# Layer two's group gathers stand one batch further forward in GpSimd's order

## Chip, core and metric

One core of one Trainium2 chip runs the whole program. The metric is the device time of one launch in microseconds; three runs of the kernel before gave 3247.24, 3247.81 and 3248.17 us, so its median is 3247.81 us.

## What is computed

The reference is a graph block over 6,250 nodes of 256 features and 106,250 edges that are sorted by destination. Its parts, cut to what matters here:

```python
xn = layernorm(x)
# graph attention, two layers: 8 heads x 64, then 1 head x 256
e     = leaky_relu(el[src] + er[dst], 0.2)
ex    = exp(e - segment_max(e, dst)[dst])
out   = segment_sum(ex / segment_sum(ex, dst)[dst] * feat[src], dst)
x = x + gnn(xn) + mix(xn)          # mix: linear attention
# eight experts for every node, weighed by one gate
w = softmax(h @ Wr + br)
h = relu(bn(h @ W1[e])); h = relu(bn(h @ W2[e])); y += w[:, e] * (h @ Wo[e] + bo[e])
x = x + experts(layernorm(x))
```

## The kernel before

A program for one core, with every engine's order written out by hand. Passes follow one another: nodes, index, edge pass of layer one, hidden features, edge pass of layer two. Only the last one is touched.

**Layer two's edge pass** (`edge_pass`, lines 1424 to 1663) walks over the edges in 52 batches n = 0 to 51 of 16 steps j = 0 to 15. Below, (n, j) is step j of batch n. Each step handles 128 edges, one to a partition. Four batches make one of the 13 groups g = 0 to 12, and a group's edges cover the edges of 4 blocks of 121 nodes.

- GpSimd (POOL) fetches the feature row of each edge's source, one indirect DMA for a step (line 1514, "row gather"). Three batches of buffers stand ready (`L2.buffers` is 3), so the row gather of (n, j) waits until VectorE has done step (n-3, j).
- VectorE (DVE) makes the softmax terms of a batch in `head` (lines 1562 to 1584; called for batch n+1 at step 14 of batch n, since `L2.ahead` is 14; it waits for all 16 row gathers of batch n+1), and then adds up one step after another (lines 1607 and 1624). ScalarE (ACT) scales the rows (line 1647).
- SyncE (SP) stores eight sums at a time (line 1487). The sum over lanes of a group, its "tails", is made by `Tails` when the group is over: `vector_join` at step (4g+4, 12) and stores at lines 1309 and 1311, which count up `tails.out`.

**The experts** (`Experts`, from line 1826) lie beside these batches on TensorE (PE). Their input needs the sums of the nodes of a group, which are read back by **eight group gathers** (line 1957: for each of 4 blocks one from the stored sums and one from the stored tails). The first of them waits for the stores of the group, for its tails' stores and for the turn of group g-1 on PE (lines 1950 to 1953).

- DVE uses what they fetch in `below` (line 2033) at step (4g+6, 3), and goes on with `shares`, four `join` and `spread` in the same batch, and `norm` (line 2083) at (4g+7, 5).
- PE turns the result (`turn`, line 2265) and starts expert 0 of the group (`first_layer`, line 2225). The eight experts then take two to a batch in batches 4g+8 to 4g+11; DVE adds the result of expert 2 at (4g+10, 1) and (4g+10, 2), and that of expert 3 at (4g+10, 8) and (4g+10, 9) (`add_result`, line 2013). PE may be one expert ahead of these additions (line 2247).
- ACT empties PE's banks between the layers (`keep`, line 2160).

Where POOL issues the group gathers is set by `Experts.pool`, which the row loop calls behind each row gather, and `Experts.pool_last` behind the last one.

Of the kernel before, what the change touches and what calls it, by code (L numbers as in the profile page):

```python
# [21 lines left out]
Q = 13  # L22
PB = NB // Q
J = T // Q
CAP = P * J
KB = NB // Q
# [109 lines left out]
def node_pass(nc, a, k):  # L136
    with Scope(nc, "na") as s:
# [72 lines left out]
        @block.gpsimd  # L210
        def _(pool):
            nc.gpsimd.iota(io_i[:, :], [[1, P]], base=0, channel_multiplier=0).then_inc(iota_made, 1)
            nc.gpsimd.iota(iop_i[:, :], [[0, 1]], base=0, channel_multiplier=1).then_inc(iota_made, 1)
            nc.gpsimd.memset(blank[:, :], 0.0).then_inc(blanked, 1)
            pieces = flat_dst.rearrange("(c w) -> c w", w=SW)
            for n in range(NB):
                pool.wait_ge(piece_ready, n + 1)
                wait(pool, within_ready, n - 3)
                nc.gpsimd.indirect_dma_start(out=found[:, n % 4, :], out_offset=None, in_=pieces,  # L219
                                             in_offset=bass.IndirectOffsetOnAxis(ap=piece[:, n:n + 1], axis=0)  # L220
                                             ).then_inc(found_in[n % 4], 16)
# [187 lines left out]
def scatter_starts(nc, k, pool, starts, width, ready, done):  # L409

    for n in range(NB):
        wait(pool, ready, n + 1 if ready else 0)
        nc.gpsimd.indirect_dma_start(
            out=starts, out_offset=bass.IndirectOffsetOnAxis(ap=k.index[:, 0, n:n + 1], axis=0),
            in_=k.er[:, n, 0:width], in_offset=None, bounds_check=P * T - 1, oob_is_err=False).then_inc(done, 16)
# [425 lines left out]
class Mixing:  # L841
# [265 lines left out]
    def pool(self, pool, n, j):  # L1107
        pass

    def pool_last(self, pool):  # L1110
        self.tails.gather(pool, Q - 1)
# [714 lines left out]
class Experts:  # L1826
# [133 lines left out]
                                     ).then_inc(self.rows_in[i], 16)  # L1960

    def pool(self, pool, n, j):
        if n % PB == 0 and n >= 2 * PB and j < 2 * KB:
            self.gather(pool, n // PB - 2, j // 2, j % 2)

    def pool_last(self, pool):
        for g in (Q - 2, Q - 1):
            for i in range(KB):
                for j in range(2):
                    self.gather(pool, g, i, j)  # L1970


    def vector_first(self, dve):
# [445 lines left out]
```

## Time and profile before

| | |
|---|---|
| median of the runs | 3247.81 us |
| span of the profiled execution | 3526.7 us |
| first row gather of layer two | 1884.11 us |
| group gathers, first and last | 2068.76 and 3379.01 us |
| PE, DVE, ACT, POOL busy over the span | 61%, 65%, 54%, 61% |

The record of the profiled execution has its span and no time beside it. The span is 278.9 us (8.6%) above the median of the runs without a profile, so times of the profile are not times of the runs. Shares over the whole span average over passes with different limits; what matters here is the part from 1884 us on, and within it the entry up to about 2165 us, in which PE has next to nothing to do, and the long stretch behind it.

### The profile page before, as it was taken

Reading aid. Unit: us, or ns where it says so; the run is one execution under the profiler, and the core shown is the slowest. Engines: PE = TensorE matmul, PEld = TensorE weight load, DVE = VectorE, ACT = ScalarE, POOL = GpSimd, SP = SyncE. Lnnn points to the kernel's source line nnn. Section 1 sums busy time; section 2 is a strip of 40 time slices with the busy share of each in tenths; the row PEclk is TensorE's granted clock in tenths of the full one; section 3 lists DMA queues with packets and bytes.
Section 4 is the critical chain, followed back from the end, with each engine's and each line's share of the span. In section 5 each row is a group of like instructions: output and inputs, shape, how many; then the busy total and the mean of one; then the engine's idle time right before and its main releaser. Section 6 shows DMA issues by size and latency. Waiting matters only on the chain. (4 is left out here: it accounts for less than half of the span.)

```text
span 3526.7 us, 33756 instructions
## 1 busy us (share of the span) xinstructions
PE 2158.3 (61%) x7294; PEld 1353.6 (38%) x7294; DVE 2302.8 (65%) x5558; ACT 1906.1 (54%) x6229; POOL 2134.4 (61%) x2028
## 2 busy tenths in 40 slices
PE   6700455555544454544581006888898888888999
PEld 5600333333333332333361003544454444554565
DVE  7882788888988888888563235655466554665631
ACT  3300778787867667766462224544455444554532
POOL 3337677777767777764475666666666666666200
PEclk9855566666755555555796557989898998989999
DMA  6413899999989999998544465555565555555310
GB/s 230 122 21 103 312 338 345 341 348 337 374 330 364 369 345 358 364 348 318 156 127 116 151 226 186 163 167 177 177 190 160 171 173 174 188 171 169 136 33 12
DMA packets 244661, 783.82 MB, mean 222 GB/s; under 512 B 70282, under 2 KB 118253, under 8 KB 217801
## 3 DMA queue, kind: packets, MB, share of 16 engines
q0 software_dynamic: 127664, 369.53, 33.2%
q1 hardware_dynamic: 86715, 391.15, 29.1%
q10 hardware_dynamic: 30078, 20.99, 2.4%
q8 instruction: 59, 0.97, 0.1%
q14 instruction: 145, 1.19, 0.1%
HBM read 404.26 MB, written 378.13 MB: 222 GB/s over the span
## 5 line engine op out<-in xcount | busy, mean ns | idle before, releaser
L1514 POOL DMA_INDIRECT e_rows<-scratch_table,k_src x1664 | 1742.9, 1047 | 816.0 <-issue 400.3
L1624 DVE SCALAR_TENSOR_TENSOR e_ring<-e_ring,k_same,e_rows 128x520 f32<-128x520 f32 (+1 forms) x1560 | 967.6, 620 | 505.0 <-ACT e_rows L1647 179.0
L1647 ACT ACTIVATE e_rows<-e_rows 128x64 f32<-128x64 f32 (+1 forms) x4160 | 1196.9, 371 | 36.4 <-issue 24.9
L2251 PE MATMUL e_p_y<-e_wfo,e_h 128*121 128x256 f32 x1664 | 418.3, 407 | 116.4 <-DVE e_y L2013 67.6
L2251 PEld LDWEIGHTS e_p_y<-e_wfo,e_h 128*121 128x121 f32 x1664 | 325.8, 198 | 224.9 <-issue 128.5
L2225 PE MATMUL e_p_a<-e_xt,e_wf 128*128 128x484 f32 x832 | 387.4, 611 | 10.2 <-ACT e_h L2160 6.5
L2160 ACT ACTIVATE e_h<-e_p_a,e_shift,e_scale 128x484 f32<-128x484 f32 x208 | 151.9, 749 | 435.0 <-remote 282.5
L2237 PE MATMUL e_p_b<-e_h,e_wf 128*128 128x484 f32 x832 | 362.6, 578 | 13.8 <-ACT e_h L2160 11.5
L2013 DVE SCALAR_TENSOR_TENSOR e_y<-e_p_y,e_w,e_y 121x256 f32<-121x256 f32 x416 | 181.0, 476 | 248.5 <-PE e_p_y L2251 101.1
L1017 PE MATMUL e_p_kv<-e_wkv,nd_feat 128*121 128x512 f32 x208 | 190.0, 1066 | 107.2 <-DVE nd_feat L922 73.5
L1593 DVE TENSOR_TENSOR e_rows<-e_rows,e_shared 128x4096 f32<-128x4096 f32 x52 | 229.7, 4416 | 22.5 <-issue 8.9
L2160 ACT ACTIVATE e_h<-e_p_b,e_shift,e_scale 128x484 f32<-128x484 f32 x208 | 152.3, 749 | 164.8 <-PE e_p_b L2237 76.3
L2225 PEld LDWEIGHTS e_p_a<-e_xt,e_wf 128*128 128x128 f32 x832 | 168.6, 206 | 179.6 <-issue 161.2
L2237 PEld LDWEIGHTS e_p_b<-e_h,e_wf 128*128 128x128 f32 x832 | 154.2, 192 | 183.9 <-issue 173.7
L1053 PE MATMUL e_p_q<-k_ident,e_low 121*128 121x121 f32 x104 | 32.4, 410 | 305.6 <-DVE e_low L948 282.5
L1031 PE MATMUL e_p_c<-e_vext,e_kphi 121*128 121x129 f32 x208 | 63.0, 397 | 163.4 <-ACT e_low L984 99.5
L1639 ACT ACTIVATE e_wr<-e_d 128x8 f32<-128x8 f32 (+1 forms) x104 | 21.2, 204 | 212.6 <-issue 69.0
L1053 PEld LDWEIGHTS e_p_q<-k_ident,e_low 121*128 121x128 f32 x104 | 14.8, 198 | 311.1 <-DVE e_low L948 286.8
L1017 PEld LDWEIGHTS e_p_kv<-e_wkv,nd_feat 128*121 128x121 f32 x208 | 58.0, 309 | 175.3 <-issue 92.9
L1173 PE MATMUL e_p_x<-k_ident,e_fin 128*8 128x128 f32 (+1 forms) x26 | 8.1, 311 | 189.3 <-ACT e_fin L1168 189.3
L219 POOL DMA_INDIRECT na_found<-in_dst,na_piece x52 | 54.8, 1054 | 94.5 <-DVE na_piece L271 94.5
L1031 PEld LDWEIGHTS e_p_c<-e_vext,e_kphi 121*128 121x128 f32 x208 | 45.1, 268 | 172.0 <-ACT e_low L984 107.0
(438 smaller groups left out, 3569.4 us busy)
## 6 DMA issues: line engine op xcount, KB each, us to landing
scratch_rows_a<-e_ring SPq DMA_DIRECT2D x104, 2112.0 KB
scratch_sums<-e_ring SPq DMA_DIRECT2D x104, 1032.0 KB
e_rows<-scratch_table,k_src POOLq DMA_INDIRECT x1664
scratch_table<-na_frow ACTq DMA_DIRECT2D x52, 245.8 KB
scratch_table<-hi_frow ACTq DMA_DIRECT2D x52, 124.8 KB
na_x<-in_x SPq DMA_DIRECT2D x13, 484.0 KB
e_wkv<-in_x SPq DMA_DIRECT2D x52, 121.0 KB
scratch_res<-e_wkv SPq DMA_DIRECT2D x52, 121.0 KB
```

Source lines behind the costliest of these rows:

```text
L219: nc.gpsimd.indirect_dma_start(out=found[:, n % 4, :], out_offset=None, in_=pieces, in_offset=bass.IndirectOffsetOnAxis(ap=piece[:, n:n + ...
L1017: nc.tensor.matmul(self.p_kv[0:BK, :], self.k.feat[:, t, kt, :], self.wkv[:, kt, :], start=kt == 0, stop=kt == 1)
L1031: last = nc.tensor.matmul(self.p_c[:, m * (P + 1):(m + 1) * (P + 1)], part[0:BK, m * P:(m + 1) * P], self.vext[:, m, :], start=False, stop ...
L1514: nc.gpsimd.indirect_dma_start(out=rows[:, n % B, g, :], out_offset=None, in_=table, in_offset=bass.IndirectOffsetOnAxis(ap=k.src[:, n * G ...
L1593: c(nc.vector.tensor_tensor(v, v, broad(share(b)[:, AH:H, 1:G1].rearrange("p h j -> p j h"), dim), ALU.mult))
L1624: nc.vector.scalar_tensor_tensor(ring[:, i, j - c0, 0:W + H], prev, k.same[:, n * G + j:n * G + j + 1], rows[:, rb, j, 0:W + H], ALU.mult, ...
L1647: last = nc.scalar.activation(rows[:, rb, j, at], rows[:, rb, j, at], ACT.Copy, scale=rows[:, rb, j, W + h:W + h + 1])
L2013: last = nc.vector.scalar_tensor_tensor(y, self.p_y[bank][0:BK, i % 2 * D:(i % 2 + 1) * D], self.w[:, i, e:e + 1], y, ALU.mult, ALU.add)
L2160: self.nc.scalar.activation(h[:, e % 2, mt, :], p[mt][:, 0:GN], ACT.Relu, bias=self.shift[:, layer, 2 * e + mt:2 * e + mt + 1], scale=self ...
L2225: last = nc.tensor.matmul(self.p_a[mt][:, 0:GN], self.wf1[:, e, kt, mt * P:(mt + 1) * P], self.xt[:, kt, :], start=kt == 0, stop=kt == 1)
L2237: last = nc.tensor.matmul(self.p_b[mt][:, 0:GN], self.wf2[:, e, kt, mt * P:(mt + 1) * P], self.h1[:, e % 2, kt, :], start=kt == 0, stop=kt ...
L2251: last = nc.tensor.matmul(self.p_y[bank][0:BK, i * D:(i + 1) * D], self.h2[:, e % 2, kt, v:v + BK], self.wfo[:, e, kt, :], start=kt == 0, ...
```

## The change

For g up to 10 the eight group gathers of group g stand behind the first eight row gathers of batch 4g+7 rather than of batch 4g+8. Those of group 11 stand in batch 51 rather than behind the last row gather. Those of group 12 stay at the end. Their waits are unchanged, and so are all other engines.

```diff
     def pool(self, pool, n, j):
-        if n % PB == 0 and n >= 2 * PB and j < 2 * KB:
-            self.gather(pool, n // PB - 2, j // 2, j % 2)
+        if n % PB == PB - 1 and n >= 2 * PB - 1 and j < 2 * KB:
+            self.gather(pool, n // PB - 1, j // 2, j % 2)
 
     def pool_last(self, pool):
-        for g in (Q - 2, Q - 1):
-            for i in range(KB):
-                for j in range(2):
-                    self.gather(pool, g, i, j)
+        for i in range(KB):
+            for j in range(2):
+                self.gather(pool, Q - 1, i, j)
```

POOL's order at the first group, before: the block begins at the small gather of step (5, 8) (line 1499), and 41 row gathers follow, the last of them that of (8, 0).

```order
L1499 DMA e_er<-scratch_er,k_dst 128x8
L1514 DMA e_rows<-scratch_table,k_src 128x264 x41
L1957 DMA e_grow<-scratch_sums,e_index 121x258
L1514 DMA e_rows<-scratch_table,k_src 128x264
L1957 DMA e_grow<-scratch_tails_b,e_index 121x258
```

The same place now: 25 row gathers, the last of them that of (7, 0).

```order
L1499 DMA e_er<-scratch_er,k_dst 128x8
L1514 DMA e_rows<-scratch_table,k_src 128x264 x25
L1957 DMA e_grow<-scratch_sums,e_index 121x258
L1514 DMA e_rows<-scratch_table,k_src 128x264
L1957 DMA e_grow<-scratch_tails_b,e_index 121x258
```

So 16 row gathers that stood ahead of group 0's first gather stand behind it.

POOL's order at its end, before: behind the last group gather of group 10 stand 56 row gathers and then, without a row gather between, groups 11 and 12 (the first two of their 16 gathers are shown).

```order
L1957 DMA e_grow<-scratch_tails_b,e_index 121x258
L1514 DMA e_rows<-scratch_table,k_src 128x264 x56
L1957 DMA e_grow<-scratch_sums,e_index 121x258
L1957 DMA e_grow<-scratch_tails_b,e_index 121x258
L1957 DMA e_grow<-scratch_sums,e_index 121x258
```

The same end now (from the last row gather between those of group 11):

```order
L1957 DMA e_grow<-scratch_sums,e_index 121x258
L1514 DMA e_rows<-scratch_table,k_src 128x264
L1957 DMA e_grow<-scratch_tails_b,e_index 121x258
L1514 DMA e_rows<-scratch_table,k_src 128x264 x8
L1957 DMA e_grow<-scratch_sums,e_index 121x258
```

The last eight row gathers now stand behind group 11.

## Rows read from the trace of the kernel before

**Rows 1.** The page: the span, and busy time of each engine.

```profile
span 3526.7 us, 33756 instructions
PE 2158.3 (61%) x7294; PEld 1353.6 (38%) x7294; DVE 2302.8 (65%) x5558; ACT 1906.1 (54%) x6229; POOL 2134.4 (61%) x2028
```

**Rows 2.** Stretches of layer two: start:end, length, busy us, granted clock, DMA, GB/s.

```profile
1884.00:2021.00 137.00, 0.00 (x0) 0.00 (x0) 38.39 (x130) 23.29 (x65) 95.09 (x98) 0.50 0.49 148
2021.00:2032.00 11.00, 0.00 (x0) 0.00 (x0) 9.20 (x26) 6.46 (x18) 8.56 (x9) 0.50 0.93 302
2165.00:3380.00 1215.00, 1040.27 (x3262) 613.26 (x3261) 692.06 (x2110) 612.06 (x1364) 747.68 (x752) 0.91 0.54 169
```

**Rows 3.** PE's timeline at the entry: start, length, what, idle before.

```profile
2050.95 1.23 PE L1253 MATMUL e_p_w<-e_cr,e_sel 128*128 128x258 f32 x2 [4.31 <-issue]
2129.12 1.04 PE L2265 MATMUL e_p_w<-k_ident,e_grow 121*128 121x121 f32 x4 [76.94 <-DVE e_grow L2083]
```

**Rows 4.** POOL's timeline at the entry: (0, 15), (2, 0), (3, 0).

```profile
1904.10 0.94 POOL L1514 DMA_INDIRECT e_rows<-scratch_table,k_src  x1 [0.30 <-issue]
...
1927.14 0.95 POOL L1514 DMA_INDIRECT e_rows<-scratch_table,k_src  x1 [0.30 <-issue]
...
1947.38 0.98 POOL L1514 DMA_INDIRECT e_rows<-scratch_table,k_src  x1 [0.30 <-issue]
```

**Rows 5.** DVE's timeline: the first head, and batch 3 from its second step on.

```profile
1908.06 0.18 DVE L1565 TENSOR_TENSOR e_z<-e_rows,e_er 128x16 f32<-128x16 f32 x1 [2.71 <-issue]
...
2022.06 7.71 DVE L1624 SCALAR_TENSOR_TENSOR e_ring<-e_ring,k_same,e_rows 128x257 f32<-128x257 f32 x13
2029.69 0.17 DVE L1565 TENSOR_TENSOR e_z<-e_rows,e_er 128x16 f32<-128x16 f32 x1
...
2030.84 0.17 DVE L1584 TENSOR_TENSOR e_d<-e_eext,e_mext 128x16 f32<-128x16 f32 x1
```

**Rows 6.** DVE's timeline: the head of batch 5, its waits among them.

```profile
2052.86 0.17 DVE L1565 TENSOR_TENSOR e_z<-e_rows,e_er 128x16 f32<-128x16 f32 x1
...
2057.98 0.18 DVE L1572 SCALAR_TENSOR_TENSOR e_eext<-e_z 128x16 f32<-128x16 f32 x1 [4.81 <-issue]
...
2062.96 0.17 DVE L1584 TENSOR_TENSOR e_d<-e_eext,e_mext 128x16 f32<-128x16 f32 x1
```

**Rows 7.** POOL's timeline: (8, 0), first and last gather of group 0.

```profile
2067.26 1.20 POOL L1514 DMA_INDIRECT e_rows<-scratch_table,k_src  x1 [0.30 <-DVE e_ring L1624]
2068.76 1.04 POOL L1957 DMA_INDIRECT e_grow<-scratch_sums,e_index  x1 [0.30 <-issue]
...
2087.07 1.04 POOL L1957 DMA_INDIRECT e_grow<-scratch_tails_b,e_index  x1 [0.30 <-issue]
```

**Rows 8.** DVE's timeline: the use of group 0's gathers.

```profile
2093.87 0.49 DVE L1624 SCALAR_TENSOR_TENSOR e_ring<-e_ring,k_same,e_rows 128x257 f32<-128x257 f32 x1 [2.23 <-issue]
2094.27 0.16 DVE L2033 TENSOR_TENSOR e_gm<-e_grow 121x4 f32<-121x4 f32 x1
```

**Rows 9.** Group 4: POOL at (23, 0), group gathers, last row gather without a pause.

```profile
2485.59 0.94 POOL L1514 DMA_INDIRECT e_rows<-scratch_table,k_src  x1 [1.35 <-DVE e_ring L1607]
...
2510.45 1.03 POOL L1957 DMA_INDIRECT e_grow<-scratch_sums,e_index  x1 [0.30 <-issue]
...
2528.94 1.03 POOL L1957 DMA_INDIRECT e_grow<-scratch_tails_b,e_index  x1 [0.30 <-issue]
...
2541.54 0.94 POOL L1514 DMA_INDIRECT e_rows<-scratch_table,k_src  x1 [0.30 <-issue]
```

**Rows 10.** SP's timeline: the stores of group 4's tails.

```profile
2500.93 0.29 SPq L1311 DMA_DIRECT2D scratch_tails_b<-e_cr  x1
```

**Rows 11.** ACT's and DVE's timelines at group 4: the pause, and the gathers' use.

```profile
2546.15 1.40 ACT L2160 ACTIVATE e_h<-e_p_a,e_shift,e_scale 128x484 f32<-128x484 f32 x2 [18.00 <-remote]
2547.33 0.16 DVE L2033 TENSOR_TENSOR e_gm<-e_grow 121x4 f32<-121x4 f32 x1
```

**Rows 12.** PE's timeline: expert 4 of two groups that follow each other.

```profile
2449.04 3.62 PE L2251 MATMUL e_p_y<-e_wfo,e_h 128*121 128x256 f32 x16
...
2558.99 3.62 PE L2251 MATMUL e_p_y<-e_wfo,e_h 128*121 128x256 f32 x16
```

**Rows 13.** POOL by line, from 1884 to 3380 us: busy, mean ns, idle before.

```profile
L1514 POOL DMA_INDIRECT e_rows<-scratch_table,k_src x832 | 819.1, 984 | 442.2 <-issue 221.1 <-DVE e_ring L1624 201.8 <-DVE e_ring L1607 16.9
L1957 POOL DMA_INDIRECT e_grow<-scratch_tails_b,e_index x52 | 54.6, 1051 | 15.9 <-issue 15.9
```

**Rows 14.** One stretch with PE at work: DVE 14.56, POOL 14.83 us busy.

```profile
2120.00:2140.00 20.00, 10.17 (x34) 6.27 (x35) 14.56 (x50) 9.97 (x25) 14.83 (x16) 0.57 0.64 209
```

## The prediction

> **What bounds the kernel now.** I read the page first for the span [rows 1], then layer two in stretches [rows 2]. From 2165 us on PE is busy 1040 of 1215 us: the experts bound this long stretch. Ahead of it, in the entry, PE does almost nothing: it stands idle for 76.94 us until the normed rows of group 0 arrive [rows 3]. So group 0 is the one group whose gathers can set when PE's long run begins; later groups only have to be in time. The question is who sets the pace of the entry.
>
> POOL's row gathers there follow each other every 1.25 us, 16 of them from 1927.14 to 1947.38, that is 20.2 us to a batch [rows 4]. DVE can do a batch without experts in 11 us, as batch 3 shows: 13 additions in 7.71 us and a head that takes from 2029.69 to 2031.01, or 1.3 us [rows 2, 5]. Yet in the profiled execution most entry batches took more than 30 us: the head of batch 5 took from 2052.86 to 2063.13, 10.3 us for the same instructions, 4.81 us of it one wait for DVE's own instruction just before it [rows 6]. In this execution DVE was thus behind POOL, and POOL waited for free buffers: what released (8, 0) was DVE [rows 7]. Group 0's last gather was issued at 2087.07 and DVE reached its use at 2094.27, straight behind an addition at 2093.87 [rows 7, 8]. A fetch takes about 4.0 us from issue to use (the last row gather of batch 0 at 1904.10, the first head at 1908.06) [rows 4, 5], so the data was there at about 2091 and nothing was waited for, by some 3 us.
>
> Taken at its word the profile says: no wait on these gathers, so no gain. But its span is 3526.7 us against a median of 3247.8: the runs are 279 us shorter. That time must be in waits that the runs don't have, since an engine's instructions don't shrink. The late self-waits of the entry are such waits. So is a pause once in nearly every group, of which ACT's 18.00 us in group 4 is one [rows 11]; eleven of about 16 us would be 176 us, an estimate from that row, and the entry's would be most of the rest. I take it that the runs have neither.
>
> The Trainium skill, in "NOTIFIC — the notification-queue block" (Interfaces), says that the block which writes trace records holds up its producers when an internal FIFO fills, and that this can stall an engine. By that rule the pauses are the profile's own; without it they would stay in the runs, and the result would be the first rival's. No row shows a record being written; the 279 us agree with it.
>
> **The change part by part.** No work is added or removed: 8 x 13 group gathers and 832 row gathers before and after, and no other engine's order moves.
>
> *Group 0, the entry.* Without the self-waits DVE needs 11 us a batch and POOL 20.2 us, so DVE runs at POOL's heels: `head(n)` waits for the last row gather of batch n. At (6, 3) DVE asks for group 0, whose gathers stood among the rows of batch 8, two batches ahead of what DVE needs by then. POOL's time for that place is G(3, 0) = 1947.4 plus 5 batches of 20.2 plus one small gather of 1.25, or 2050; 16 interleaved issues of 18.3 + 1.0 (2068.76 to 2087.07 and its length [rows 7]) and 4.0 for the fetch give about 2074. DVE would be there at about 2036: batch 6's rows are issued by 2030 + 4, then the rest of a batch. It waits 38 us. Now the gathers stand one batch earlier: 2054. The difference is 16 row gathers, **20.2 us**. Their own waits are no bar: the tails of group 0 are joined at (4, 12), which DVE passes at about 2000 to 2010, and POOL comes to (7, 0) at 2030.
>
> *What takes some of it back.* Batch 7's last eight rows now stand behind the gathers, by 8 x 1.34 = 10.7 us, so head(7) and batch 8's start aren't earlier by the full 20.2 but by about 14. It is the next group that decides: DVE at (10, 3) asks for group 1, in POOL's order 16 row gathers earlier than before; POOL still comes last there (2074 before and 2054 now, each plus 64 x 1.25, 8 x 1.34 and 1.3, so 2166 and 2146), while by PE's pace DVE would be there at 2145 and 2131 (start 24 us behind group 0's gathers before, 14 us earlier now; then four experts of 94/8 us, below). PE, at most one expert ahead, waits for the addition of expert 3 behind it. From there PE paces: 109.95 us from expert 4 to expert 4 in the profile [rows 12], less the pause of 16, is 94; POOL needs 64 x 1.25 + 8 x 1.34 + 1.3 = 92. PE's whole chain lies 20 us earlier, up to the end: **-20 us**. If POOL is a bit slower than PE (its mean of 984 ns and 0.30 between make 64 x 1.284 + 8 x 1.35 + 1.3 = 94.3 [rows 13]), POOL paces all groups, its last row gather comes when it came, and only group 11's move of 8 row gathers counts, 10 us. I keep 20 as the term and 10 as its weak end.
>
> *Groups 1 to 11.* POOL now comes to the gathers when DVE is at (4g+4, 0), but the tails are joined at (4g+4, 12). In group 4 POOL was at (23, 0) at 2485.59 and the tails were issued at 2500.93; with 2 us to land [an estimate between 0 and the 4.0 above] POOL is held for about 16 us [rows 9, 10]. Behind it in POOL's queue stand the rows of batch 23 and all later ones. What covers it: POOL was far ahead, and behind the hold it needs 23 issues, about 30 us, for batch 23, whose head comes two batches later, about 47 us. The group's own gathers then go out from 2503 rather than 2510.45, 7 us earlier, and they were not waited for (2547.33 against a last issue at 2528.94 [rows 9, 11]). Price 0; if the cover is gone, what the hold exceeds it by. Bounds: up to 3 us won in each group where DVE waited unseen at (4g+6, 3), mostly hidden beneath PE; up to 2 us lost.
>
> *The end.* The last eight row gathers move behind group 11, 10.7 us later; their head is at step (50, 14), two batches on. Group 12's stay. Price 0.
>
> Sum: 3247.8 - 20 = **3228 us**, or 3506 against the profile's own span, if that execution had the entry of the runs.
>
> **The rivals.** *The entry's self-waits are real* (no gain): then DVE is behind POOL as in the profile, group 0's gathers had 3 us to spare, and moving them changes nothing: 3248, at most 3 us either way. For it: the profile shows nothing else. Against: 279 us. The Trainium skill's "SBUF — State Buffer" (Who interferes with whom) has a rule for such real waits: VectorE and GpSimd exclude each other at a shared port pair. By it DVE is slow wherever POOL issues without pause, and the time stays 3248. The trace speaks against it: from 2120 to 2140 POOL was as busy (14.83 of 20) and DVE did 14.56 us of work [rows 14], where the entry gave 38 of 137 [rows 2].
>
> *POOL's run without a pause grows* (slower). The pause in group 4 came while POOL had issued from 2485.59 to 2541.54 with hardly a gap, 56 us [rows 9], and ended with ACT at 2546.15. Held for the tails and then late, POOL issues all 72 gathers of a group in one run of 92 us. If the pauses are in the runs too and grow with the run's length, 18 becomes 29, +11 us in eleven groups: 3370. If the hold starves DVE only, by 1 to 2 us a group, 3260. It decides from where POOL's lead is under about 23 issues when it reaches (4g+7, 0).
>
> *POOL paces to the end* (a smaller gain): 3238, part of the forecast.
>
> **How the numbers follow.** About 0.2%, 6.5 us, is what a measurement tells from no change. Forecast with its weak end 0.52, no gain 0.33, slower 0.15. The range reaches from 3212 (20 plus what unseen waits, 1.5 us in eleven groups, would give) to 3256, which takes in no gain and a small loss and leaves out the long-run rival. The forecast's own range is 3212 to 3240.
>
> **What would show it.** Right: in the changed profile the first group gather stands one batch earlier on POOL, and POOL shows one long wait for the tails' store in each group; DVE reaches L2033 of group 0 with no wait, and L2083 and PE's first L2265 earlier if the profile's self-waits let it. Since that profile carries its own waits, its span may not show the 20 us; the runs must. Wrong: runs within 6 us (entry not at POOL's pace), or row waits at L1565 and a PE idle time before L2251 that grew (the hold is not covered).

## The result and the profile after

| | median us (range, runs) | to before, 95% interval |
|---|---|---|
| before | 3247.24 (3246.28 to 3248.17, 5) | 1 |
| changed | 3234.02 (3231.66 to 3234.93, 5) | 0.996, 0.9947 to 0.9972 |

The change makes the kernel 13.2 us faster (9 to 17 by the interval). 3228 had been forecast, that is a gain of 20 us.

The page of the changed kernel: span, busy time by engine, and PE's and POOL's rows of the table of 40 slices (busy tenths).

```profile
span 3229.8 us, 33756 instructions
PE 2092.9 (65%) x7294; PEld 1328.0 (41%) x7294; DVE 2306.6 (71%) x5558; ACT 1898.3 (59%) x6229; POOL 2129.3 (66%) x2028
PE   6900455655545555445558201899999999999999
POOL 2417777777777777777457677777777777777310
```

From the 27th slice to the 37th PE shows nines and POOL sevens; the text below comes back to this. The span is 4 us under the runs' median. The profiled execution of before had a span 279 us above its runs [rows 1], so 3526.7 less 3229.8 is no gain, and the two can't be compared. So the kernel before was profiled once more (e1 below: span 3244.8, run 3246.7), and all that follows is read against that trace. Line 2033 of before is line 2032 of the changed kernel.

**Where the time went.** DVE's timeline of before, e1: the use of the group gathers of groups 0, 1, 4, 10 and 11 (start, length, idle time before it and what ended it).

```profile
2003.58 0.19 DVE L2033 TENSOR_TENSOR e_gm<-e_grow 121x4 f32<-121x4 f32 x1 [33.12 <-DMA e_grow<-scratch_tails_b,e_index]
2097.60 0.17 DVE L2033 TENSOR_TENSOR e_gm<-e_grow 121x4 f32<-121x4 f32 x1 [20.44 <-DMA e_grow<-scratch_tails_b,e_index]
2379.53 0.17 DVE L2033 TENSOR_TENSOR e_gm<-e_grow 121x4 f32<-121x4 f32 x1 [9.19 <-DMA e_grow<-scratch_tails_b,e_index]
2944.44 0.22 DVE L2033 TENSOR_TENSOR e_gm<-e_grow 121x4 f32<-121x4 f32 x1 [7.87 <-DMA e_grow<-scratch_tails_b,e_index]
3029.01 0.16 DVE L2033 TENSOR_TENSOR e_gm<-e_grow 121x4 f32<-121x4 f32 x1
```

The same five of the changed kernel, where [rows 8] and [rows 11] showed none of these waits.

```profile
1984.07 0.17 DVE L2032 TENSOR_TENSOR e_gm<-e_grow 121x4 f32<-121x4 f32 x1 [13.29 <-DMA e_grow<-scratch_tails_b,e_index]
2078.42 0.23 DVE L2032 TENSOR_TENSOR e_gm<-e_grow 121x4 f32<-121x4 f32 x1 [15.63 <-DMA e_grow<-scratch_tails_b,e_index]
2360.84 0.17 DVE L2032 TENSOR_TENSOR e_gm<-e_grow 121x4 f32<-121x4 f32 x1 [9.18 <-DMA e_grow<-scratch_tails_b,e_index]
2923.70 0.17 DVE L2032 TENSOR_TENSOR e_gm<-e_grow 121x4 f32<-121x4 f32 x1 [8.90 <-DMA e_grow<-scratch_tails_b,e_index]
3016.27 0.16 DVE L2032 TENSOR_TENSOR e_gm<-e_grow 121x4 f32<-121x4 f32 x1 [7.00 <-DMA e_grow<-scratch_tails_b,e_index]
```

Two things stand in these ten rows. First, DVE waits for its gathers not only in the entry but in every group from 0 to 10, before and after. From group 0 to group 10 it is 94.1 us a group before ((2944.44 - 2003.58) / 10) and 94.0 after: what DVE waits for sets this pace. Second, all uses up to group 10 come some 20 us earlier, and that of group 11 only 13: before it wasn't waited for, 84.6 us behind group 10's; now it waits 7.0 us and comes 92.6 us behind.

What sets the pace is POOL's queue. The stretch of e1 from the use of group 0 to that of group 10 (length, then busy us and count of PE, PEld, DVE, ACT, POOL; clock; DMA share; GB/s):

```profile
2003.00:2944.00 941.00, 855.77 (x2827) 513.46 (x2828) 625.25 (x1908) 550.40 (x1238) 718.57 (x731) 0.96 0.66 205
```

PE is busy 91% of it and POOL 76%. But POOL's 731 gathers take 0.98 us each with 0.30 us between two of them, together 936 of the 941 us: its queue is full. This is also how the groups look on POOL's timeline of the changed kernel, at group 4: the row gather of (23, 0), with which [rows 9] begin and behind which the group's gathers now stand, the first three that follow, the last group gather and the next row gather.

```profile
2337.71 0.95 POOL L1514 DMA_INDIRECT e_rows<-scratch_table,k_src  x1 [0.30 <-DVE e_ring L1624]
2338.96 1.03 POOL L1957 DMA_INDIRECT e_grow<-scratch_sums,e_index  x1 [0.30 <-issue]
2340.30 0.94 POOL L1514 DMA_INDIRECT e_rows<-scratch_table,k_src  x1 [0.30 <-issue]
2341.55 1.03 POOL L1957 DMA_INDIRECT e_grow<-scratch_tails_b,e_index  x1 [0.30 <-issue]
...
2357.16 1.04 POOL L1957 DMA_INDIRECT e_grow<-scratch_tails_b,e_index  x1 [0.30 <-issue]
2358.50 0.94 POOL L1514 DMA_INDIRECT e_rows<-scratch_table,k_src  x1 [0.30 <-issue]
```

The group's last gather goes out at 2357.16, the use starts at 2360.84: 3.7 us. The Trainium skill, in "Perfetto Trace Analysis" (Identifying the Most-Contended Engine), takes the engine with the highest occupancy for the bottleneck, but judges TensorE by other measures than its matmuls' busy share, one of them the busy share of its weight loads. In this stretch the weight loads were busy 55% (513 of 941 us), DVE 66% and ACT 58%, so POOL's 76% comes first, and the trace agrees.

Is it the issuing on POOL that takes this time, or transfers that pile up behind it? The trace of e1 has a place that tells. POOL waited 63.59 us for the tails of group 12 and then issued the eight gathers of that group with none of its gathers under way any more. They cost it the same, 1.02 us each and 0.30 us between (the first two of them):

```profile
3088.25 1.02 POOL L1957 DMA_INDIRECT e_grow<-scratch_sums,e_index  x1 [63.59 <-DMA scratch_tails_b<-e_tl]
3089.58 1.02 POOL L1957 DMA_INDIRECT e_grow<-scratch_tails_b,e_index  x1 [0.30 <-issue]
```

So it is the issuing. The chain of waits of the changed kernel names POOL at the last wait, that of group 11:

```profile
3009.97 1.03 POOL e_grow L1957
3011.01 0.30 issue
3011.32 0.95 POOL e_rows L1514
3012.57 3.58 DMA e_grow<-scratch_tails_b,e_index
```

Nothing held POOL in this: SP had stored group 4's tails at 2323.94, 15 us before POOL asked for them, as its timeline shows.

```profile
2323.94 0.29 SPq L1311 DMA_DIRECT2D scratch_tails_b<-e_cr  x1
```

### The profile page after: what moved, and what is told of

The parts are those of the page before. It is cut to its first block and busy times, and to the rows that moved or that the text cites. A ratio compares the mean times of both kernels' runs of the same rounds, so it can differ in the third digit from the quotient of the medians.

```text
span 3229.8 us, 33756 instructions
## 1 busy us (share of the span) xinstructions
PE 2092.9 (65%) x7294; PEld 1328.0 (41%) x7294; DVE 2306.6 (71%) x5558; ACT 1898.3 (59%) x6229; POOL 2129.3 (66%) x2028
## 5 line engine op out<-in xcount | busy, mean ns | idle before, releaser
L2250 PE MATMUL e_p_y<-e_wfo,e_h 128*121 128x256 f32 x1664 | 400.2, 396 | 56.8 <-DVE e_y L2012 56.8
L2250 PEld LDWEIGHTS e_p_y<-e_wfo,e_h 128*121 128x121 f32 x1664 | 318.0, 193 | 157.5 <-issue 69.9
L2224 PE MATMUL e_p_a<-e_xt,e_wf 128*128 128x484 f32 x832 | 357.7, 573 | 0.7 <-ACT e_xt L2174 0.7
L1017 PE MATMUL e_p_kv<-e_wkv,nd_feat 128*121 128x512 f32 x208 | 188.3, 1059 | 112.3 <-DVE nd_feat L922 112.1
L2012 DVE SCALAR_TENSOR_TENSOR e_y<-e_p_y,e_w,e_y 121x256 f32<-121x256 f32 x416 | 180.9, 476 | 102.3 <-PE e_p_y L2250 102.3
L2224 PEld LDWEIGHTS e_p_a<-e_xt,e_wf 128*128 128x128 f32 x832 | 157.7, 191 | 146.4 <-issue 140.9
L413 POOL DMA_INDIRECT scratch_starts<-nd_er,k_index x52 | 60.7, 1167 | 77.9 <-DVE at_ones L732 62.3
L382 PE MATMUL na_p_f<-na_w,nd_feat 128*121 128x264 f32 x416 | 105.9, 399 | 8.8 <-ACT nd_feat L342 8.8
```

Source lines behind the costliest of these rows:

```text
L382: last = nc.tensor.matmul(p_f[b][h][0:BK, 0:D + 8], k.feat[:, n, kt, :], w1[:, kt, h, :], start=kt == 0, stop=kt == 1)
L413: nc.gpsimd.indirect_dma_start(out=starts, out_offset=bass.IndirectOffsetOnAxis(ap=k.index[:, 0, n:n + 1], axis=0), in_=k.er[:, n, 0:width ...
L1017: nc.tensor.matmul(self.p_kv[0:BK, :], self.k.feat[:, t, kt, :], self.wkv[:, kt, :], start=kt == 0, stop=kt == 1)
L2012: last = nc.vector.scalar_tensor_tensor(y, self.p_y[bank][0:BK, i % 2 * D:(i % 2 + 1) * D], self.w[:, i, e:e + 1], y, ALU.mult, ALU.add)
L2224: last = nc.tensor.matmul(self.p_a[mt][:, 0:GN], self.wf1[:, e, kt, mt * P:(mt + 1) * P], self.xt[:, kt, :], start=kt == 0, stop=kt == 1)
L2250: last = nc.tensor.matmul(self.p_y[bank][0:BK, i * D:(i + 1) * D], self.h2[:, e % 2, kt, v:v + BK], self.wfo[:, e, kt, :], start=kt == 0, ...
```

## The experiments

The kernels ran in three sets, e1 to e4, e5 to e8, and e9 to e12, each on one chip and beside the kernel before (3246.32, 3246.61 and 3245.20 us). The row of the changed kernel is from the result above. The first row has the time of before beside e1 to e4, and e1's trace. Ratios are to before, with 95% intervals. For the traces the table gives, in us behind the first row gather of layer two, the start of `below` (the use) for five groups, and the end; for e1 that is 2003.58 - 1814.85 = 188.7. From the use of group 12 to the end it is 133.1 to 133.4 us in every kernel.

| | median us | ratio | g 0 | g 1 | g 10 | g 11 | g 12 | end |
|---|---|---|---|---|---|---|---|---|
| before (e1) | 3246.32 | 1 | 188.7 | 282.8 | 1129.6 | 1214.2 | 1296.7 | 1430.0 |
| changed | 3234.02 | 0.996 | 168.9 | 263.2 | 1108.5 | 1201.1 | 1281.3 | 1414.6 |
| e2, group 0 alone | 3248.36 | 1.0003 (0.9994 to 1.0012) | 168.7 | 282.8 | 1130.5 | 1215.0 | 1297.5 | 1430.8 |
| e3, group 11 alone | 3247.98 | 1.0005 (0.9996 to 1.0014) | 187.8 | 281.7 | 1129.4 | 1213.2 | 1295.6 | 1429.0 |
| e4, groups 1 to 10 | 3245.68 | 0.9994 (0.9985 to 1.0003) | 188.9 | 264.9 | 1109.5 | 1212.8 | 1293.8 | 1427.1 |
| e5, groups 10, 11 | 3242.36 | 0.9988 (0.9979 to 0.9997) | 188.3 | 283.2 | 1122.7 | 1213.4 | 1293.7 | 1427.1 |
| e6, half a batch more | 3228.93 | 0.9947 (0.9933 to 0.9961) | 161.5 | 256.1 | 1106.3 | 1199.0 | 1279.3 | 1412.6 |
| e7, four more gathers | 3321.85 | 1.0227 (1.0212 to 1.0243) | 174.0 | 273.8 | 1194.4 | 1293.8 | 1374.9 | 1508.0 |
| e8, three fewer | 3191.87 | 0.9828 (0.9813 to 0.9843) | 168.6 | 259.2 | 1073.5 | 1162.5 | 1242.7 | 1376.1 |
| e9, groups 1 to 11 | 3234.63 | 0.9964 (0.9951 to 0.9978) | 188.6 | 265.0 | 1109.4 | 1202.4 | 1283.4 | 1416.8 |
| e10, a batch more | 3262.89 | 1.0052 (1.0038 to 1.0066) | 162.3 | 256.8 | 1132.1 | 1228.6 | 1309.2 | 1442.5 |
| e11, e6 again | 3232.18 | 0.9957 (0.9944 to 0.9971) | 161.4 | 256.0 | 1105.9 | 1198.6 | 1278.9 | 1412.2 |
| e12, changed again | 3236.01 | 0.997 (0.9959 to 0.9981) | 168.7 | 262.7 | 1109.3 | 1202.1 | 1283.1 | 1416.4 |

**e1, the kernel before once more**, no edit.

> The kernel before, unchanged, for a trace whose span is like the time of the runs (the first one's was 279 us longer). Theory A (GpSimd paces every group): its span is about 3243 us, GpSimd issues with hardly a gap from the first row gather of layer two to the last, VectorE waits at L2033 of all groups 0 to 11 for the last group gather, by 8 to 28 us each, and a group takes 94 us. Theory B (the entry decides, then TensorE paces): long waits at L2033 for groups 0 and 1 only, later ones under 3 us, and GpSimd waits for buffers in every group.

Its span is 3244.8 us, 282 below that of the first profile. The entry of [rows 6], DVE's timeline at the head of batch 5, now reads:

```profile
1941.30 0.18 DVE L1565 TENSOR_TENSOR e_z<-e_rows,e_er 128x16 f32<-128x16 f32 x1 [6.72 <-DMA e_rows<-scratch_table,k_src]
...
1941.66 0.18 DVE L1572 SCALAR_TENSOR_TENSOR e_eext<-e_z 128x16 f32<-128x16 f32 x1
...
1942.46 0.17 DVE L1584 TENSOR_TENSOR e_d<-e_eext,e_mext 128x16 f32<-128x16 f32 x1
```

1.3 us rather than 10.3, no self-wait, and a wait of 6.72 us for POOL's rows. The late self-waits and pauses were in that one execution alone. Theory A's waits are there, 7.7 to 33.1 us at each of the groups 0 to 10, and POOL has no gap of more than 0.35 us from the use of group 0 to that of group 10; at group 11 there is no wait, which theory A had not expected. Theory B had the waits of groups 2 to 10 under 3 us.

**e2 to e4, the parts of the change.** Each sets which groups stand early; the others stand as before. For e2:

```diff
     def pool(self, pool, n, j):
-        if n % PB == 0 and n >= 2 * PB and j < 2 * KB:
-            self.gather(pool, n // PB - 2, j // 2, j % 2)
+        early = (0,)
+        g = n // PB - 1
+        if n % PB == PB - 1 and g in early and j < 2 * KB:
+            self.gather(pool, g, j // 2, j % 2)
+        g = n // PB - 2
+        if n % PB == 0 and g >= 0 and g not in early and j < 2 * KB:
+            self.gather(pool, g, j // 2, j % 2)
```

> Only group 0's eight gathers are moved forward. Theory A: the time stays that of before (3247, ratio 1.000), since GpSimd's queue up to its last group gather is as long as it was. Theory B: nearly the whole gain, 13 us (ratio 0.996).

No gain. Group 0 is used 20 us earlier, and group 1 where it was. DVE's timeline, groups 0 and 1:

```profile
1982.13 0.17 DVE L2039 TENSOR_TENSOR e_gm<-e_grow 121x4 f32<-121x4 f32 x1 [12.71 <-DMA e_grow<-scratch_tails_b,e_index]
2096.15 0.23 DVE L2039 TENSOR_TENSOR e_gm<-e_grow 121x4 f32<-121x4 f32 x1 [35.01 <-DMA e_grow<-scratch_tails_b,e_index]
```

All that the entry had won is waited away at the next group. Theory B falls.

e3, the same with:

```diff
-        early = (0,)
+        early = (Q - 2,)
```

> Only group 11's gathers are moved, ahead of the last eight row gathers. Theory A: nearly the whole gain, 10 to 13 us (ratio 0.996), since those eight row gathers of 1.25 us are all that leaves the path. Theory B: no change.

No gain either, so theory A falls as it was put. POOL's and SP's timelines at group 11 show something new: POOL reaches the group's first gather at 2993.8 and is held until the tails are stored.

```profile
2992.85 0.95 POOL L1514 DMA_INDIRECT e_rows<-scratch_table,k_src  x1 [0.30 <-DVE e_ring L1624]
3002.46 1.03 POOL L1957 DMA_INDIRECT e_grow<-scratch_sums,e_index  x1 [8.67 <-DMA scratch_tails_b<-e_cr]
```

```profile
2999.89 0.29 SPq L1311 DMA_DIRECT2D scratch_tails_b<-e_cr  x1
```

From the store's issue to the gather it is 2.6 us. The use, 83.8 us behind that of group 10, was not waited for: with group 10 where it was, group 11 can't be used sooner.

e4, groups 1 to 10:

```diff
-        early = (0,)
+        early = tuple(range(1, Q - 2))
```

> Groups 1 to 10 are moved, 0 and 11 stay. Theory A: no change, or up to 3 us won where GpSimd had waited for a buffer. Theory B: no change or a few us. A loss would speak for a hold at the tails' store.

Group 10 is used 20 us earlier, and group 11 waits for nearly all of it to be given back: its use comes 1.4 us earlier than before. DVE's timeline, groups 10 and 11:

```profile
2927.62 0.17 DVE L2039 TENSOR_TENSOR e_gm<-e_grow 121x4 f32<-121x4 f32 x1 [9.27 <-DMA e_grow<-scratch_tails_b,e_index]
3030.93 0.17 DVE L2039 TENSOR_TENSOR e_gm<-e_grow 121x4 f32<-121x4 f32 x1 [19.40 <-DMA e_grow<-scratch_tails_b,e_index]
```

So the three parts together give 13 us and none of them gives it alone. What fits is a new theory (C): POOL is the clock, each use stands at its gathers' place in POOL's queue or some 85 us behind the use before, whichever is later, and the end hangs on groups 10 and 11.

**e5, groups 10 and 11 alone.**

```diff
-        early = (0,)
+        early = (Q - 3, Q - 2)
```

> The kernel before, with the gathers of groups 10 and 11 alone one batch earlier. Theory C (formed after the first four runs: GpSimd issues without a gap and is the clock of groups 0 to 10; the end hangs on when group 10 and then group 11 are used, since a group that was not waited for comes 84.7 us after the one before): group 9 is used at 1035.4 us after layer two's first row gather as before, group 10 can be used at the earliest 84.7 later, 1120.1, rather than 1129.6, and group 11 at 1204.9 rather than 1214.2. Gain 9 us, ratio 0.997, with groups 0 to 9 untouched. Rival B (the entry has a share in the gain): no gain, ratio 1.000, since group 0 is late. Rival D (the gain needs every group early at once): no gain.

4 us and not 9, and even these are barely clear of noise: the trace of e4, whose runs show no gain, ends as early (1427.1). The reason is the hold of e3 once more, at group 10 (POOL's timeline):

```profile
2901.55 0.95 POOL L1514 DMA_INDIRECT e_rows<-scratch_table,k_src  x1 [0.30 <-issue]
2911.51 1.04 POOL L1957 DMA_INDIRECT e_grow<-scratch_sums,e_index  x1 [9.01 <-DMA scratch_tails_b<-e_cr]
```

The tails of group 10 are stored some 58 us behind the use of group 9 (2909.05 against 2850.60). In the changed kernel POOL comes to group 10's gathers 72 us behind that use, but here, where group 9 stands late, already 52 us behind it. It waits 9.01 us, and all of its queue moves back by as much: the use of group 11 is waited for and comes at 1213.4. Theory C lacked this: the first group that is moved pays a hold, unless its tails are there.

**e6, half a batch more**, on top of the change.

```diff
-        if n % PB == PB - 1 and n >= 2 * PB - 1 and j < 2 * KB:
+        if n % PB == PB - 2 and n >= 2 * PB - 2 and j >= G - 2 * KB:
+            j -= G - 2 * KB
             self.gather(pool, n // PB - 1, j // 2, j % 2)
```

> The changed kernel, with the gathers of groups 0 to 11 another half batch earlier, behind the rows 8 to 15 of batch 4g+6. Theory C: each use is at GpSimd's place in its queue, so groups 0 to 11 are used another 8 row gathers, 10 us, earlier, and the end with them, less some 2 us where heads of batches now wait for their rows (their lead over the last row gather was 6 to 10 us, and 2.8 is the least): about 3226 us, ratio to before 0.9935. Rival E (the tails' store holds GpSimd: it was issued 15 us before GpSimd came there, now 5): no more gain than the changed kernel, 0.996, or slower, with GpSimd idle in each group. Rival F (TensorE paces from the entry on, as the prediction had it): the same as the changed kernel but for the entry, 10 us earlier, too; then the wait of DVE for groups 2 to 10 would be gone and not only as long as before.

Faster than before by 18 us, less than expected. DVE's timeline at group 4:

```profile
2344.80 0.18 DVE L1565 TENSOR_TENSOR e_z<-e_rows,e_er 128x16 f32<-128x16 f32 x1 [9.22 <-DMA e_rows<-scratch_table,k_src]
...
2350.74 0.15 DVE L2033 TENSOR_TENSOR e_gm<-e_grow 121x4 f32<-121x4 f32 x1
```

The wait for the group has gone, and in its stead DVE waits 9.22 us for the rows of batch 22, whose last gathers now stand between the group's. It is POOL's queue again, at another place. Group 4 is used 539.5 us behind the first row gather against 545.6, groups 11 and 12 only 2 us earlier. POOL comes 11 us behind the tails' store here and is not held, so rival E falls; against rival F e7 and e8 tell.

**e7 and e8, more and less work for POOL**, both on top of the change.

```diff
+        if j == 0 and g < Q - 1:
+            wait(pool, self.spare_in, 16 * (KB * g + i))
+            nc.gpsimd.indirect_dma_start(out=self.spare[:, :], out_offset=None, in_=src,
...
+                                         ).then_inc(self.spare_in, 16)
```

> The changed kernel with four more gathers in each group 0 to 11, which copy rows that nobody reads into a tile of their own. Theory C (GpSimd's queue is the clock): each group costs four more issues of 1.3 us, 5.3 us, over groups 0 to 11 up to 64 us: some 3295 us, ratio to before 1.014, and DVE's wait for each group stays or grows. Rival F (TensorE paces): its period of 94 would hide most of it and the time would rise by under 10 us.

87 us more than the changed kernel by the two ratios (0.0267 of 3247), where 61 had been expected. A group takes 102.3 us: (3011.05 - 2090.35) / 9, from the use of group 1 to that of group 10.

```profile
2090.35 0.22 DVE L2040 TENSOR_TENSOR e_gm<-e_grow 121x4 f32<-121x4 f32 x1 [20.95 <-DMA e_grow<-scratch_tails_b,e_index]
...
3011.05 0.17 DVE L2040 TENSOR_TENSOR e_gm<-e_grow 121x4 f32<-121x4 f32 x1 [16.69 <-DMA e_grow<-scratch_tails_b,e_index]
```

That is 8.3 more than 94.0. Four gathers of 1.04 us with their 0.30 us are 5.4; the other 3 are of the edit's own making, since each of its gathers waits for the one before it to land, as POOL's groups by line show in that stretch:

```profile
L1965 POOL DMA_INDIRECT e_spare<-scratch_sums,e_index x36 | 37.6, 1043 | 34.9 <-DMA e_spare<-scratch_sums,e_index 26.7 <-issue 8.2
```

26.7 us in nine groups are 3.0 a group. Both kinds reach the end in full.

e8 leaves gathers out, and with them a part of the sums, so it computes something else than the reference:

```diff
+        if g and i and not j:
+            return
...
-            dve.wait_ge(self.rows_in[i], 32 * (g + 1))
+            dve.wait_ge(self.rows_in[i], 32 * (g + 1) - (16 * g if i else 0))
```

> The changed kernel without three of the eight gathers of each of the groups 1 to 12: the partial sums of blocks 1 to 3 of a group are not fetched, so that these blocks join whatever their tile held. Theory C: GpSimd's period falls by 3 x 1.3 = 4 us a group, from 94 to 90, and the end comes 11 x 4 = 44 us earlier, unless TensorE with its gaps of some 6 us a group taken away (88 us) ends the gain first: 3190 to 3200 us, ratio to before 0.984. Rival F (TensorE paces): no gain over the changed kernel, 3234 us.

3191.87 us, as theory C has it. DVE's timeline, groups 1 and 10:

```profile
2075.64 0.20 DVE L2034 TENSOR_TENSOR e_gm<-e_grow 121x4 f32<-121x4 f32 x1 [11.63 <-DMA e_grow<-scratch_tails_b,e_index]
...
2889.96 0.16 DVE L2034 TENSOR_TENSOR e_gm<-e_grow 121x4 f32<-121x4 f32 x1 [6.10 <-DMA e_grow<-scratch_tails_b,e_index]
```

90.5 us a group, 3.5 less for three gathers of 1.34 us each (4.0). DVE still waits some 6 us in each group, so the work apart from POOL takes 84 to 85 us here too. Both kernels exclude that TensorE paces these groups.

**e9, the whole change but for group 0.** Theory G is theory C with the hold.

```diff
-        early = (0,)
+        early = tuple(range(1, Q - 1))
```

> The kernel before, with the gathers of groups 1 to 11 one batch earlier and those of group 0 where they stood. Theory G (formed after eight runs: GpSimd is the clock; each group is used at its place in GpSimd's queue; the first group of those moved is free of a hold only if its tails are stored before GpSimd comes there): group 1's tails went out at 234 to 235 us after layer two's first row gather with group 0 late, and GpSimd comes to its moved place at 240, so nothing is held, group 2 is used at 357 as in the changed kernel, and all the rest follows: the whole gain of 13 us, ratio 0.996, though the entry is as late as before. Theory B, the prediction's (group 0 is the one group that sets when TensorE's long run begins): the entry stays late, so there is no gain, ratio 1.000.

The whole gain, with the entry as late as before. DVE's timeline, groups 0, 1 and 11:

```profile
2004.65 0.17 DVE L2039 TENSOR_TENSOR e_gm<-e_grow 121x4 f32<-121x4 f32 x1 [32.78 <-DMA e_grow<-scratch_tails_b,e_index]
2081.02 0.17 DVE L2039 TENSOR_TENSOR e_gm<-e_grow 121x4 f32<-121x4 f32 x1 [2.60 <-DMA e_grow<-scratch_tails_b,e_index]
...
3018.45 0.22 DVE L2039 TENSOR_TENSOR e_gm<-e_grow 121x4 f32<-121x4 f32 x1 [8.45 <-DMA e_grow<-scratch_tails_b,e_index]
```

Group 1 comes 76.4 us behind group 0, with 2.6 us still waited, and at group 2 the run has caught up with that of the changed kernel.

**e10, a whole batch more**, on top of the change.

```diff
-        if n % PB == PB - 1 and n >= 2 * PB - 1 and j < 2 * KB:
+        if n % PB == PB - 2 and n >= 2 * PB - 2 and j < 2 * KB:
```

> The changed kernel, with the gathers of groups 0 to 11 a whole batch earlier still, between the first eight row gathers of batch 4g+6. Theory G: no use comes earlier than with half a batch more, since there DVE already waited for the last row gather of batch 4g+6, which stays where it is. And GpSimd would come to the group's first gather 10 us sooner, at 57.2 + 1 us after the use of the group before, where the tails are issued at 57.2 and land 2.8 later: it is held for some 2.5 us in each group, its queue behind it too, so the period grows from 94.4 to 96.9 and the end comes 11 x 2.5 = 27 us later than with half a batch more: about 3256 us, ratio to before 1.003, GpSimd idle about 2.5 us a group. Rival H (what counts is only how early the group's gathers stand): 10 us earlier again, 3216 us. Rival I (the hold is hidden by GpSimd's lead): the same as half a batch more, 3229 us.

Slower than before. POOL's timeline at group 4, and POOL's waits from 2072 to 3011 us (what waited, for what: us in total, times, longest):

```profile
2322.37 0.95 POOL L1514 DMA_INDIRECT e_rows<-scratch_table,k_src  x1 [0.30 <-issue]
2326.07 1.04 POOL L1957 DMA_INDIRECT e_grow<-scratch_sums,e_index  x1 [2.76 <-DMA scratch_tails_b<-e_cr]
```

```profile
POOL e_grow L1957 <- DMA scratch_tails_b<-e_cr: 29.4, 9, 4.0
```

The hold is 3.3 us on average in the nine groups of this row, 4.0 at most, where 2.5 had been expected, the group takes 97.2 us ((2947.51 - 2072.26) / 9, the uses of groups 1 and 10), and the median is 3262.89 against 3256. Rivals H (3216) and I (3229) fall.

**e11 and e12, half a batch more beside the change**, on one chip.

> The gathers another half batch earlier, once more, beside the changed kernel on the same chip. Theory G: DVE's wait for the group is gone and one for the rows of batch 4g+6 has taken its place; the uses come 6 us earlier in the middle groups and 2 us earlier at groups 11 and 12, so it is 2 to 5 us faster than the changed kernel, ratio to before about 0.995. Rival: no difference from the changed kernel that can be told.

> The changed kernel again, beside the others. All theories: 3234 us, ratio to before 0.996.

3232.18 against 3236.01: 3.8 us in favour of half a batch more, as large as expected, but the two intervals (0.9944 to 0.9971, 0.9959 to 0.9981) overlap. The trace of e11 ends 4.2 us earlier than that of e12, e6's 2.0 us earlier than the first one of the changed kernel. So half a batch more is the fastest full version here, by little, and its lead over the change is not shown beyond doubt.

## Why the prediction was right and where it was wrong

The direction was right, and the gain is two thirds of what was forecast. The mechanism that was to give it is not the one that did, so the nearness of the two numbers is in good part luck.

- **The profile's 279 us are waits that the runs lack.** Right in the main: e1 shows none of the waits. But the ground given, that an engine's instructions don't shrink, fails for PE: its busy time was 2158.3 us in the first profile [rows 1] and 2089.3 in e1, 69 us less, at a mean granted clock of 0.747 and 0.768. The Trainium skill's "NOTIFIC — the notification-queue block" (Interfaces) was named for their cause; no run here shows that it was. The thirteen later profiles have spans within 7 us of their runs' medians. The port rule of "SBUF — State Buffer" (Who interferes with whom) was taken there for all of DVE's work, as a ground of the rival without a gain. The trace of e1 speaks against that once more: a head took 1.3 us while POOL issued without a gap.
- **The entry.** Right in its sizes: 33.1 us of wait at group 0 (38 forecast), 13.3 left, the use 19.8 us earlier (20.2 forecast); group 1 also 19.6 earlier. The sign "DVE reaches L2033 of group 0 with no wait" did not come, and its own sum had not allowed it: 38 less 20 leaves a wait. One reading was off: in the first profile the starts of the first nine heads lie 28.1, 36.4, 39.2, 17.9, 23.2, 23.8, 45.4 and 13.2 us apart, so three of eight batches took more than 30 us and not most.
- **"From there PE paces ... PE's whole chain lies 20 us earlier, up to the end."** This is the step that failed, and with it the reading that group 0 is the one group whose gathers can set PE's run. POOL paces up to group 10 before and up to group 11 after. The reading rested on PE's busy share, 1040 of 1215 us [rows 2]. The prediction had put PE's period at 94 by taking a pause of 16 from 109.95 [rows 12], and POOL's at 92 or, by the means of [rows 13], 94.3; the second was right (94.1), the first 9 too long: where a group was not waited for it took 84.6 us (e1, group 11; 83.8 in e3, 86.3 at group 10 of e5). So 20 us in the entry are worth nothing (e2), and all the rest gives the whole gain without them (e9).
- **The size.** The weak end, "POOL paces all groups, its last row gather comes when it came, and only group 11's move of 8 row gathers counts, 10 us", named the right clock. Its term was near: group 11's last gather went out 11.4 us earlier, and the use moved by 13.1, because before it stood not at POOL's place but 1.7 us later, behind group 10. But group 11's move by itself is worth nothing (e3). With group 10 it gives 4 us at most (e5), and with all the groups from 1 on the whole (e9); no number of groups between was run. The end moved by 15.4 in the traces: 13.1 and 2.3 between the uses of groups 11 and 12 (82.5 us before, 80.2 after). Where those 2.3 come from is open: all kernels in which group 11 was waited for have 80.2 to 81.1; of those without a wait, e1 to e3 have 82.4 to 82.5, and e6, e10 and e11 80.3 to 80.6. A trace is one execution, and the two of the changed kernel end 1.8 us apart; the medians of the runs moved by 13.2.
- **The hold for the tails.** 16 us a group had been forecast, at no price. In the change there is none: POOL comes 15 us after the store, since the uses, and with them the joining of the tails, moved by the same 20 us as POOL's place did. So the sign "POOL shows one long wait for the tails' store in each group" did not come. The hold came only where a late group was the first to be moved: 8.7 us at group 11 (e3) and 9.0 at group 10 (e5). It was not hidden there, as the prediction had it, but moved the whole queue: POOL has no lead that covers it. At group 1, the first to be moved in e4 and e9, there was none: the tails went out at 235 us behind the first row gather, and POOL came at 240.
- **The end.** Right: the last eight row gathers, 10 us later, cost nothing; group 12's use follows group 11's by no more than before.
- **The rivals.** The one on the slow side, POOL's run of gathers that grows, was wrong in its cause, since the pauses aren't in the runs; a hold in every group does make the kernel slower (e10), one batch further on.

## What to carry to other kernels

Find the clock of a long loop by its period, and by an engine whose gaps are all of one small size; the busy share of the matmuls pointed at PE here, 91% against POOL's 76%. If one in-order queue is the clock, moving a step forward in it gains only if no later wait on that queue gives it back, and if what the moved step waits for comes forward with it. Before any row is believed, hold the profile's span against the times of the runs, and take a profile that is 9% too long again.

## What was not expected of the hardware

- One profiled execution of the same program was 282 us (8.7%) longer than another, with waits in it for instructions long done (4.81 us at the head of batch 5) and pauses of up to 19.91 us; of the thirteen later profiles of this study none is more than 3 us above its runs' median. What caused them was not tried.
- GpSimd's indirect DMAs went out at 1.25 us each in unbroken runs of hundreds. 0.30 us of each is between two of them, and no trace shows less. In the stretch above 731 x (0.98 + 0.30) makes 936 of 941 us. A group gather cost POOL as much behind 63.59 us of idle time as in the full queue (1.02 against 1.03 to 1.04 us).
- From the issue of a group's last gather (121 rows) to its use, where DVE waited for it, it was 3.4 to 4.1 us, in the entry with PE idle as well as in the long stretch; only group 1 of e4 and e9 took 6.0 and 6.1 us, for a reason that stays open.
